# Units of 128 steps of two batches in the second chunk, an early first 32 steps, and a re-costed order

## The chip, the cores and the metric

The kernel runs on one core of one Trainium2 chip. The metric is the device time of one execution in microseconds (us), lower is better.

## The reference

The input x has 4 batches (B) of 1024 time steps (T) and 256 channels (C), all float32. Two layers follow each other, and each is wrapped as x + layernorm(layer(layernorm(x))).

```
layer 1:  px = xn @ W_state^T + b_state ; g = sigmoid(xn @ W_gate^T + b_gate)
          state = tanh(px[t] + state)   one step after the other, 1024 steps
          out[t] = g[t] * state
layer 2:  h = rms(xn) ; q, k = rms per head (16 heads of 16), v = h @ wv^T
          causal softmax attention over 1024 keys, @ wo^T, added (channels 64 to 255)
          router over 4 experts, the two best weighted ; experts of width 512
          (gelu MLP, gated silu MLP, four-layer gelu MLP, bottleneck gelu MLP)
```

So a position can enter layer 2 only when the serial recurrence has reached it, and its attention needs the keys and values of all earlier positions of its batch.

## The kernel before

**Head.** The input is normalised in eight pieces of 128 steps of all four batches (`xin`, `hst` statistics, `hsc` scaling, `htr` transposes, `hcp` copy, then `hpx0` and `hpx1`, the products with the two weights; `hout0` adds the bias and writes PX, from which the recurrence reads; `hgt` and `hout1` make the gate). The first recurrence step waits for `hout0` of piece 0.

**Recurrence.** Each step is one add on POOL (`sadd`) and one tanh on ACT (`stanh`) over 128 partitions x 8 elements, put ahead of all other work of these engines. Four chunks of 256 steps are held in two PX buffers.

**Units.** Layer 2 is cut into 16 units of 256 positions, four to a chunk. `tiles_of_time` says which. In the first chunk a unit holds 128 steps of two batches, so that units 0 and 1 can start after 128 steps. In the other three chunks a unit holds 256 steps of one batch. A unit goes through: gating and layernorms (`pgate`, `ptr`, `pln`, `pu`), projections (`qh` to `vm`), keys and queries (`kh`, `kt`, `qq`, `qt`), the maxima of its scores (`mxm` on PE, `mxr` on DVE), scores with exp (`sc`, `ex`, causal mask `msk` on POOL outside the first chunk, by a matmul of a mask in it), the product with the values (`av`), output projection and router, and the experts (`up`, `dn`). float32 products are split in high and low parts of the matmul type.

Keys go to DRAM (`ktd`) and values too (`vd`); each is stored in four transfers, one to a group of four heads (`kst`, `vst`), and read back by group for the maxima (`ktm`) and the scores (`kts`, `vl`).

**Order.** `arrange()` lists every operation with its engine, an assumed duration, an assumed latency, its predecessors and a due time (`START` of the unit plus `AT` of the stage). `Plan.run` simulates the five engines and, at each free moment of an engine, takes the ready operation with the lowest due time; `STAY` adds a penalty to an operation that needs another table of ACT or another tiling mode of PE. The order so found is written out as a fixed instruction list for each engine, with semaphores between. The assumed durations are only used for this; the chip runs the fixed lists.

Of the kernel before, what the change touches and what calls it, by code (L numbers as in the profile page):

```python
# [16 lines left out]
NU = NCH * B  # L17
NT = 2 * B
HEADS, HD = 16, 16
KR = 64  # L20
NV = 17
VG = 4 * NV + 15
M0 = 64
# [25 lines left out]
HOP = 0.06  # L49
DRAIN = 0.25  # L50
# [4 lines left out]
WINDOW, LOW, HIGH, FRESH = 3.413, 0.38, 0.75, 80.0  # L55

STALL = {"wsh": 0.3, "wsp": 0.45, "gll": 0.45, "kh": 0.12, "pgate": 0.15, "qq": 0.06, "hsc": 0.05, "fin": 0.05, "pln": 0.03, "pu": 0.03}
STAY = {"pe": 18.5, "act": 7.0}

START = (114.6, 163.8, 192.7, 269.5, 332.7, 421.8, 507.9, 597.9, 743.8, 801.4, 926.0, 996.4, 1096.7, 1187.3, 1295.6, 1383.6)  # L60
AT = {"piece": (-65.1, 79.3, 93.0, 117.5),
      "post": (73.5, 53.5, -11.6, 4.0),
      "prep": (-32.9, -50.6, -75.5, -31.9),
      "value": (-168.0, 5.7, -122.1, -102.7),
      "key": (-92.9, -70.4, 23.2, -60.9),
      "query": (-70.1, -15.7, -105.7, -9.8),
      "max": (-55.3, -48.9, -46.0, -51.3),
      "maxima": (1.8, 4.8, 14.5, 33.1),
      "bound": (97.6, -38.5, 63.2, 74.1),
      "score": (20.8, 39.5, 20.4, 48.1),  # L70
      "scores": (18.6, 9.7, 15.8, 8.7),
      "av": (18.9, -22.6, 2.7, 0.5),
      "merge": (36.4, -20.4, -11.9, 0.7),
      "out": (-203.1, 8.4, -74.1, -92.8),
      "gate": (-58.6, -112.8, -61.9, -36.5),
      "l1": (38.7, 246.6, 204.8, 191.9),
      "e0up": (141.5, 167.2, 99.3, 296.6),
      "l2": (241.4, 262.9, 274.5, 274.1),
      "e0dn": (304.8, 265.3, 456.7, -58.1),
      "e1": (248.8, 254.1, 341.0, 226.9),  # L80
      "l3": (253.5, 307.5, 179.0, 266.6),
      "e3dn": (182.7, 315.9, 233.6, 257.0),
      "e1dn": (285.7, 322.0, 304.5, 354.3),
      "l4": (216.1, 314.5, 172.6, 308.5),
      "e3up": (250.0, 261.2, 290.1, 275.3),
      "e3out": (240.7, 251.3, 293.6, 381.5),
      "fin": (203.7, 196.0, 239.1, 437.5)}


class Plan:  # L90
# [21 lines left out]
    def run(self):  # L112
# [15 lines left out]
        while True:  # L128
# [4 lines left out]
            for e in ready:  # L133
# [19 lines left out]
                if e == "pe":  # L153
                    us *= 2.0 if slow else 1.0
                    t0, t1 = now, now + us
                    while t0 < t1:
                        w = int(t0 / WINDOW + 1e-9)
                        t = min(t1, (w + 1) * WINDOW)
                        streamed[w] += t - t0
                        t0 = t  # L160
# [53 lines left out]
def tiles_of_time(u):  # L214


    c, b = divmod(u, B)
    return [(2 * (u % 2) + i, u // 2) for i in range(2)] if c == 0 else [(b, 2 * c + i) for i in range(2)]


def keys_before(u):

    if u < B:
        return [w for w in (u - 2, u) if w >= 0]
    c, b = divmod(u, B)
    return [b // 2, 2 + b // 2] + [B * k + b for k in range(1, c + 1)]


def key_blocks(u):
    return u // 2 + 1 if u < B else 2 * (u // B) + 2  # L230


def jobs_of(u):

    return [(g, (0, 1)) for g in range(4)] if u < 2 * B else [(g, (pl,)) for g in range(4) for pl in range(2)]
# [13 lines left out]
def arrange():  # L249
# [10 lines left out]
    for i, w in enumerate(("x0", "bs", "bg", "x1", "q", "k", "v", "wo", "gw", "n1", "n2", "qn", "kn")):  # L260
        add("sp", ("wl", w), 0.35, 20.0 + 3 * i, lat=4.0)
# [5 lines left out]
    for i, w in enumerate(PIECES):  # L267
        free = [("wsp", PIECES[i - 4])] if i >= 4 else [("hpx0", 2 * NCH - 1), ("hpx1", 2 * NCH - 1)]
        d = AT["piece"][0] + AT["piece"][1] * i
        add("sp", ("wl", w), 0.35, d, *free, lat=4.5)  # L270
        add("dve", ("wsh", w), 0.43, d, ("wl", w))
        add("dve", ("wsp", w), 0.7, d, ("wsh", w), take={"W": (("wst", w),)})
        add("sp", ("wst", w), 0.35, d, ("wsp", w), lat=3.0)
    for w in DOWNS:
        add("sp", ("wdd", w), 0.35, 80.0, lat=6.0)


    for n in range(2 * NCH):
        c, s = divmod(n, 2)
        d = 6.0 * n  # L280
        add("sp", ("xin", n), 0.35, d, *([("htr", n - 2, 3)] if n >= 2 else []), lat=3.5)
        add("dve", ("hst", n), 3.75, d, ("xin", n))
        for i in range(4):
            add("dve", ("hsc", n, i), 0.42, d, ("hst", n))
            add("pe", ("htr", n, i), 0.22, d, ("hsc", n, i), *([("htr", n, i - 1)] if i else [("ident",)]), mode="128",
                take={"P2": (("hcp", n),), "xnT": (("hpx0", n), ("hpx1", n))} if i == 0 else None, lat=DRAIN)
        add("dve", ("hcp", n), dve(1024), d, ("htr", n, 3))
        for gate in range(2):
            staged = gate == 1 or c >= 2
            add("pe", (f"hpx{gate}", n), 3.45, d + 8 * gate, ("hcp", n), ("wl", "x1" if gate else "x0"), mode="128",  # L290
# [5 lines left out]
            else:  # L296
                add("dve", ("hout0", n), 1.4, d, ("hpx0", n), ("cbx", 0))
            if staged:
                add("sp", ("hsv", n, gate), 0.35, d + 9, (f"hout{gate}", n), lat=3.0)
# [12 lines left out]
    for c in range(2, NCH):  # L312
        add("sp", ("pxl", c), 0.4, 0.0, *[("hsv", 2 * c + s, 0) for s in range(2)], ("stanh", L * (c - 1)),
            *[("pgate", 4 * (c - 2) + b) for b in range(B)], lat=8.0)
# [3 lines left out]
    for u in range(NU):  # L318
# [6 lines left out]
        add("sp", ("gl", u), 0.35, d - 20, ("hsv", rows[0][1], 1), ("hsv", rows[1][1], 1), ("wsp", "v"), lat=3.0, take={"G": (("ptr", u),)})  # L325
        add("sp", ("xl", u), 0.35, d - 20, ("ptr", u), lat=3.0, take={"XR": (("x1st", u), ("pu", u))})
# [7 lines left out]
        add("sp", ("x1st", u), 0.35, d, ("pln", u), lat=2.5)  # L334
# [14 lines left out]
        add("sp", ("vst", u), 0.8, d, ("vc", u), lat=3.7)  # L349
# [1389 lines left out]
```

## Time and profile before

| what | value |
|---|---|
| median of three runs | 1585.9 us (1583.05 to 1587.18) |
| profiled execution, its own time | 1589.69 us |
| its span, first to last instruction | 1588.0 us |
| mean granted TensorE clock | 0.933 |
| busy: PE, DVE, ACT, POOL | 88%, 69%, 60%, 20% |
| DMA engines, mean share | 56.6% |

PE is the TensorE matmul row, PEld its weight loads, DVE is VectorE, ACT is ScalarE, POOL is GpSimd, SPq is the queue on which SyncE issues DMAs. The granted clock is a share of 2.4 GHz: 0.5 is the 1.2 GHz level.

### The profile page before, as it was taken

What the parts mean: (1) busy time and instruction counts of PE and PEld (TensorE: products, weight loads), DVE (VectorE), ACT (ScalarE), POOL (GpSimd) and SP (SyncE); (2) the same over time, 40 slices, a digit from 0 to 9 for tenths busy, and PEclk for the clock granted to TensorE, in tenths of its full rate; (3) what the DMA queues carried; (4) which work ended last, traced back from release to release, by engine and by line L of the source; (5) the groups of instructions that cost most, each with busy time, mean ns of one, the idle gap of its engine ahead of it and who ended that gap; (6) DMA issues with size and microseconds to landing.
All of it is one profiled execution on the core that took longest, in us unless ns stands there. A gap on an engine that the chain in (4) does not pass through costs nothing. (4 is left out here: it accounts for less than half of the span.)

```text
span 1588.0 us, 33694 instructions
## 1 busy us (share of the span) xinstructions
PE 1403.0 (88%) x12320; PEld 1108.8 (70%) x12320; DVE 1098.6 (69%) x2916; ACT 952.3 (60%) x2092; POOL 319.2 (20%) x1146
## 2 busy tenths in 40 slices
PE   6915679999979799998998999999999999999997
PEld 3404567889867568688885577876686667857697
DVE  7776577553886975858888569786788777773342
ACT  2535465675556777775555673538546676468941
POOL 3343333223333323232332110001000010000000
PEclk9956578999998999899998899999999999999999
DMA  5585336754675545546656455665656657556343
GB/s 170 147 285 151 112 103 195 217 152 142 181 227 184 184 138 169 184 125 201 204 177 191 150 161 168 223 193 153 205 178 207 202 170 216 180 189 202 123 144 112
DMA packets 244276, 278.54 MB, mean 175 GB/s; under 512 B 37136, under 2 KB 167696, under 8 KB 243856
## 3 DMA queue, kind: packets, MB, share of 16 engines
q1 hardware_dynamic: 244112, 276.39, 56.6%
q8 instruction: 99, 1.62, 0.4%
q14 instruction: 65, 0.53, 0.1%
HBM read 234.18 MB, written 43.45 MB: 175 GB/s over the span
## 5 line engine op out<-in xcount | busy, mean ns | idle before, releaser
L1702 POOL TENSOR_TENSOR AD<-PX 128x8 f32<-128x8 f32 x1023 | 250.4, 245 | 553.3 <-ACT PX L928 537.3
L928 ACT ACTIVATE PX<-AD 128x8 f32<-128x8 f32 x1023 | 219.3, 214 | 232.0 <-POOL AD L1702 229.8
L996 ACT ACTIVATE work<-PS 128x1024 f32<-128x1024 f32 (+1 forms) x312 | 288.7, 960 | 79.5 <-PE PS L1042 77.8
L1501 DVE TENSOR_REDUCE mx<-PS 128x2 f32<-128x1024 f32 (+3 forms) x256 | 256.7, 1020 | 81.0 <-PE PS L1042 79.9
L1042 PE MATMUL PS<-work,vlx 128*32 128x256 f32 (+2 forms) x2816 | 240.6, 381 | 18.3 <-ACT work L996 7.5
L1042 PE MATMUL PS<-EP,u_e_l 128*128 128x256 f32 x1024 | 199.4, 289 | 6.9 <-DVE EP L1367 4.5
L1709 POOL TENSOR_SCALAR_AFFINE_SELECT work<-work 128x512 f32<-128x512 f32 x96 | 63.8, 674 | 638.1 <-ACT work L996 637.9
L1042 PE MATMUL PS<-WB,work 128*128 128x192 f32 x1024 | 181.2, 330 | 3.6 <-ACT work L1021 1.3
L1021 ACT ACTIVATE work<-PS 128x512 f32<-128x512 f32 x176 | 104.2, 596 | 132.7 <-PE PS L1042 131.2
L1042 PE MATMUL PS<-EP,WB 128*128 128x256 f32 x640 | 182.3, 285 | 0.0
L1042 PE MATMUL PS<-KT,QT 64*128 64x512 f32 (+3 forms) x768 | 151.9, 434 | 27.8 <-DVE mx L1501 12.9
L1042 PEld LDWEIGHTS PS<-EP,u_e_l 128*128 128x128 f32 x1024 | 164.0, 192 | 14.8 <-issue 10.3
L1042 PEld LDWEIGHTS PS<-WB,work 128*128 128x128 f32 x1024 | 164.9, 190 | 10.0 <-issue 4.0
L1042 PE MATMUL PS<-XF,WB 128*128 128x256 f32 x576 | 163.5, 284 | 0.0
L1042 PEld LDWEIGHTS PS<-work,vlx 128*32 128x32 f32 (+1 forms) x2816 | 87.6, 115 | 103.3 <-issue 49.6
L1042 PE MATMUL PS<-QT,KT 64*128 64x256 f32 (+1 forms) x1344 | 142.7, 315 | 15.9 <-ACT work L996 7.1
L1042 PEld LDWEIGHTS PS<-QT,KT 64*128 64x128 f32 x1344 | 99.9, 193 | 66.3 <-issue 45.6
L1042 PEld LDWEIGHTS PS<-KT,QT 64*128 64x128 f32 x768 | 72.8, 197 | 75.6 <-issue 27.1
L1042 PEld LDWEIGHTS PS<-EP,WB 128*128 128x128 f32 x640 | 124.3, 194 | 0.0
L1501 DVE TENSOR_REDUCE mxb<-PS 128x2 f32<-128x256 f32 (+3 forms) x128 | 104.7, 818 | 14.4 <-PE PS L1042 14.1
L1042 PEld LDWEIGHTS PS<-XF,WB 128*128 128x128 f32 x576 | 111.2, 193 | 0.1
L1021 ACT ACT_TABLE_LOAD x58 | 74.4, 1283 | 53.3 <-PE PS L1042 52.6
(170 smaller groups left out, 2345.8 us busy)
## 6 DMA issues: line engine op xcount, KB each, us to landing
KT<-ktd SPq DMA_DIRECT2D x112, 512.0 KB, 4.8
WB<-wlo_e_l SPq DMA_DIRECT2D x160, 256.0 KB, 3.0
WB<-wlo_e_up SPq DMA_DIRECT2D x64, 256.0 KB, 3.0
ktd<-KTs SPq DMA_DIRECT2D x128, 128.0 KB, 2.2
WB<-wlo_e_w SPq DMA_DIRECT2D x64, 256.0 KB, 2.9
WB<-wdn_e_down SPq DMA_DIRECT2D x64, 192.0 KB, 2.7
KT<-ktd SPq DMA_DIRECT2D x48, 256.0 KB, 3.5
KT<-ktd SPq DMA_DIRECT2D x32, 384.0 KB, 4.1
```

The source lines that it names most:

```text
L928: eng.activation(cur, AD[n % 2], ACT.Tanh).then_inc(of(*key), 1)
L996: eng.activation(pt[:, :, :, q0:L], two("sc", *a).rearrange("p a (l q) -> p a l q", l=2)[:, :, :, q0:L], ACT.Exp).then_inc(of(*key), 1)
L1021: eng.activation(half_of(hidden(u, name), h), one("up", u, name, h), ACT.Gelu).then_inc(of(*key), 1)
L1042: return eng.matmul(o, l, r, start=start, stop=stop, skip_group_check=skip)
L1501: eng.tensor_reduce(o, two("mxm", *a)[:, :, 0:w], AX, ALU.max, negate=True).then_inc(of(*key), 1)
L1702: eng.tensor_tensor(AD[n % 2], PX[c % 2][:, :, :, t], PX[(n - 1) // L % 2][:, :, :, (n - 1) % L], ALU.add).then_inc(of(*key), 1)
L1709: eng.affine_select(out=p, in_=p, compare_op=ALU.is_ge, fill=0.0, base=0, pattern=[[0, 2], [0, 2], [1, 128]], channel_multiplier=-1).then_ ...
```

## The change

1. **Second chunk.** `tiles_of_time` gives units 4 to 7 (`u < PAIRS`, with PAIRS = 8) 128 steps of two batches, as the first chunk had. Units 4 and 5 hold steps 256 to 383, units 6 and 7 steps 384 to 511. Their scores (`sc`) and value products (`av`) are issued per batch on 128 columns where one instruction had 256, their loads (`gl`, `ktm`, `kts`, `vl`) are two transfers each, score keys are loaded in portions of two blocks, and the mask on POOL covers a whole 128x1024 tile once instead of two 128x512 tiles.
2. **Head.** The first 32 steps of the four batches go ahead as a piece of their own (`xinf`, `hstf`, `hscf`, `htrf`, `hcpf`, `hpxf`, `houtf`), 128 rows. Piece 0 is loaded as 32-step rows, by four transfers for the first part and four for the rest; the rest of piece 0 then has 384 columns in `hpx0`.
3. **Stores.** The keys of a unit's half and the values of a unit are each stored in one transfer; `ktd` and `vd` lose their group axis, so a load of values reads 332 bytes for each key block and partition where it read the blocks as one run.
4. **Order.** Nearly all `START` and `AT` values, the assumed durations and latencies of DMAs and of `sadd`, HOP, DRAIN, the clock model's thresholds, STALL, and STAY (PE 18.5 to 24.2, ACT 7.0 to 0.9) are new. The lists of instructions of every engine therefore come in another order.

```diff
+PAIRS = 2 * B
+VW = HEADS * NV + 15
-HOP = 0.06
-DRAIN = 0.25
+HOP = 0.04
+DRAIN = 0.18
-STAY = {"pe": 18.5, "act": 7.0}
+STAY = {"pe": 24.2, "act": 0.9}
...
-    return [(2 * (u % 2) + i, u // 2) for i in range(2)] if c == 0 else [(b, 2 * c + i) for i in range(2)]
+    return [(2 * (u % 2) + i, u // 2) for i in range(2)] if u < PAIRS else [(b, 2 * c + i) for i in range(2)]
...
+def blocks_of_load(u):
+    return 2 if u < PAIRS else 4
...
+    add("sp", ("xinf",), 1.4, -20.0, lat=3.5)
+    add("dve", ("hstf",), 2.3, -20.0, ("xinf",))
+    add("dve", ("hscf",), 0.42, -20.0, ("hstf",))
+    add("pe", ("htrf",), 0.25, -20.0, ("hscf",), ("ident",), mode="128",
+        take={"P1": (("hcpf",),), "xnT": (("hpx0", 0), ("hpx1", 0))}, lat=DRAIN)
+    add("dve", ("hcpf",), dve(256), -20.0, ("htrf",))
+    add("pe", ("hpxf",), 0.9, -20.0, ("hcpf",), ("wl", "x0"), mode="128", take={"P1": (("houtf",),)}, lat=DRAIN)
+    add("dve", ("houtf",), 0.62, -20.0, ("hpxf",), ("wl", "bs"))
...
-        px = [("hout0", 2 * c + t // 128)] if c < 2 else [("pxl", c)]
+        px = [("houtf",)] if n < 32 else [("hout0", 2 * c + t // 128)] if c < 2 else [("pxl", c)]
-            add("pool", ("sadd", n), 0.20, -1000.0, ("stanh", n - 1), *px)
+            add("pool", ("sadd", n), 0.235, -1000.0, ("stanh", n - 1), *px)
...
-            add("sp", ("kst", u, s), 1.0, d, ("kc", u, s), lat=2.5)
+            add("sp", ("kst", u, s), 0.65, d, ("kc", u, s), lat=2.9)
...
+                elif kind == "xinf" or key == ("xin", 0):
+                    for b in range(B):
+                        x = A["L0_attn_x"][b, 0:128, :].rearrange("(i t) d -> t i d", t=32)
+                        i = slice(0, 1) if kind == "xinf" else slice(1, 4)
+                        eng.dma_start(half(0)[32 * b:32 * b + 32, i, :], x[:, i, :]).then_inc(of(*key), 16)
...
-                    for g in range(4):
-                        eng.dma_start(ktd[b, g, :, :, 128 * t:128 * t + 128],
-                                      plain(KTs[:, 2 * g:2 * g + 2, :])).then_inc(of(*key), 16)
+                    eng.dma_start(ktd[b, :, :, 128 * t:128 * t + 128], plain(KTs)).then_inc(of(*key), 16)
...
-                        eng.dma_start(vl[:, 0:n, :], vd[u % B, g, :, 0:n, :]).then_inc(of(*key), 16)
+                        eng.dma_start(vl[:, 0:n, :], vd[u % B, :, 0:n, 4 * NV * g:4 * NV * g + VG]).then_inc(of(*key), 16)
...
-                            if c:
+                            if u >= PAIRS:
                                 ins = mm(ps[:, par, 256 * pl + q0:256 * pl + 256],
...
                             else:
                                 for i in range(2):
                                     ins = mm(ps[:, par, 256 * pl + 128 * i:256 * pl + 128 * i + 128],
...
+                    if u < PAIRS:
+                        p = piece(1024 * place[("sc", *a), "PT"], 1024).rearrange("p (n q) -> p n q", q=128)
+                        eng.affine_select(out=p, in_=p, compare_op=ALU.is_ge, fill=0.0, base=0, pattern=[[0, 8], [1, 128]],
+                                          channel_multiplier=-1).then_inc(of(*key), 1)
+                        continue
```

## Rows read from the trace of the kernel before

**Rows 1.** The page, busy us, share of the span, instructions of each engine.
```profile
PE 1403.0 (88%) x12320; PEld 1108.8 (70%) x12320; DVE 1098.6 (69%) x2916; ACT 952.3 (60%) x2092; POOL 319.2 (20%) x1146
```
**Rows 2.** Busy time by stretch: stretch, length, engines, clock, DMA share, GB/s.
```profile
84.00:103.00 19.00, 0.00 (x0) 0.00 (x0) 13.85 (x27) 6.32 (x30) 9.46 (x29) 0.50 0.99 334
...
280.00:400.00 120.00, 116.46 (x1174) 107.37 (x1173) 59.43 (x213) 80.24 (x212) 31.65 (x131) 0.97 0.56 170
400.00:600.00 200.00, 174.74 (x1514) 138.72 (x1513) 161.87 (x406) 132.21 (x354) 64.86 (x241) 0.92 0.60 183
...
920.00:1560.00 640.00, 611.10 (x5766) 475.47 (x5767) 436.48 (x1033) 389.91 (x488) 34.30 (x52) 1.00 0.59 183
```
**Rows 3.** Busy time of line 928 (the recurrence's tanh) up to two times.
```profile
0.00:285.00 285.00, 82.52 (x384) 0.77 0.56 167
0.00:402.00 402.00, 109.56 (x512) 0.83 0.56 168
```
**Rows 4.** Timeline of the head: start, us, engine, line, operation, tiles.
```profile
0.80 0.99 SPq L799 DMA_DIRECT2D UU<-in_L_attn_x  x2
1.84 0.51 SPq L745 DMA_DIRECT2D vlx<-in_L_attn_W_state  x1
4.70 1.41 DVE L1319 BATCH_NORM_STATS2 st<-UU 128x6 f32<-128x256 f32 x4 [4.70 <-DMA UU<-in_L_attn_x]
13.45 1.22 DVE L1388 COPY work<-PS 128x1024 f32<-128x1024 f32 x1
14.81 5.66 PE L1042 MATMUL PS<-work,vlx 128*128 128x512 f32 x8 [3.83 <-DVE work L1388]
22.29 1.40 DVE L1402 TENSOR_SCALAR PX<-PS,bx 128x512 f32<-128x512 f32 x2
23.73 0.22 ACT L925 ACTIVATE PX<-PX 128x8 f32<-128x8 f32 x1 [21.64 <-DVE PX L1402]
```
**Rows 5.** DMA issues of the whole kernel: count, KB each, us from issue to landing.
```profile
ktd<-KTs SPq DMA_DIRECT2D x128, 128.0 KB, 2.2
...
vlx<-vd SPq DMA_DIRECT2D x16, 332.0 KB, 3.6
...
UU<-in_L_attn_x SPq DMA_DIRECT2D x8, 512.0 KB, 5.0
...
vlx<-vd SPq DMA_DIRECT2D x16, 41.5 KB, 2.0
...
vlx<-in_L_attn_W_state SPq DMA_DIRECT2D x1, 256.0 KB, 5.0
```
**Rows 6.** Timeline of PE at the head's end and unit 0's start.
```profile
77.71 2.74 PE L1042 MATMUL PS<-work,vlx 128*128 128x512 f32 x6
103.10 1.11 PE L1045 MATMUL PS<-ident,G 128*128 128x128 f32 x4 [22.65 <-DVE G L1417]
```
**Rows 7.** Timeline of PE in scores and value products at full clock.
```profile
292.21 0.67 PE L1042 MATMUL PS<-QT,KT 64*128 64x128 f32 x8
292.81 0.64 PE L1042 MATMUL PS<-work,vlx 128*32 128x128 f32 x16
...
487.08 0.98 PE L1042 MATMUL PS<-QT,KT 64*128 64x256 f32 x12 [0.26 <-issue]
491.96 0.64 PE L1042 MATMUL PS<-work,vlx 128*32 128x256 f32 x8 [0.87 <-ACT work L996]
498.73 0.74 PE L1042 MATMUL PS<-QT,KT 64*128 64x256 f32 x8
```
**Rows 8.** Waits of PE in the whole kernel: us in total, times, longest.
```profile
PE PS L1042 <- ACT work L996: 15.3, 32, 1.2
...
PE PS L1042 <- DMA KT<-ktd: 12.8, 7, 4.7
```
**Rows 9.** Groups of ACT by shape: busy us, mean ns, idle before.
```profile
L1021 ACT ACT_TABLE_LOAD x58 | 74.4, 1283 | 53.3 <-PE PS L1042 52.6
L996 ACT ACT_TABLE_LOAD x50 | 64.2, 1283 | 11.3 <-PE PS L1042 10.5
```

More of the change, by code:

```diff
@@ new lines @@
+AT = {"piece": (-82.6, 62.8, 35.7, 89.6),
+      "post": (113.7, 24.8, 56.9, 25.0),
+      "prep": (-91.8, 19.8, -86.0, -54.9),
+      "value": (-268.5, 54.9, -16.8, -117.0),
+      "key": (-126.6, -92.8, 26.5, -121.6),
+      "query": (-72.1, 57.6, -83.2, -41.0),
+      "max": (-148.5, -85.8, -55.2, -50.8),
+      "maxima": (0.3, 21.9, 9.4, 36.4),
+      "bound": (118.4, -125.7, -38.2, 32.8),
+      "score": (3.7, 54.3, 9.0, 42.7),
+      "scores": (10.4, 3.4, 14.3, 8.8),
+      "av": (23.9, -30.2, 0.8, 8.3),
+      "merge": (33.7, -46.4, -16.6, -24.7),
+      "out": (-312.4, 67.8, -107.3, -134.2),
+      "gate": (-1.8, -69.7, -76.0, -112.8),
+      "l1": (47.6, 399.5, 139.5, 205.7),
+      "e0up": (78.8, 157.4, -22.0, 303.3),
+      "l2": (259.7, 290.5, 208.6, 442.6),
+      "e0dn": (358.7, 332.4, 460.1, -51.1),
+      "e1": (263.2, 220.4, 302.2, 273.2),
+      "l3": (249.2, 295.8, 169.8, 300.4),
+      "e3dn": (179.0, 276.7, 255.4, 319.3),
+      "e1dn": (295.9, 313.2, 359.6, 336.0),
+      "l4": (285.8, 308.1, 231.7, 333.0),
+      "e3up": (184.1, 281.9, 279.6, 341.1),
+      "e3out": (126.5, 311.0, 319.8, 392.4),
+      "fin": (313.2, -29.7, 225.2, 594.0)}
@@ L395, in arrange @@
+            for h in range((nkb + nb - 1) // nb):
+                lastkb = min(nb * h + nb - 1, nkb - 1)
+                add("sp", ("kts", u, g, h), 1.1 if u < PAIRS else 0.55, dg - 5, *keys, *([("kts", *prior["kts"])] if "kts" in prior else []), lat=1.4 + 0.72 * min(nb, nkb - nb * h), take={"KT": (("sc", u, g, lastkb),)})
                 prior["kts"] = (u, g, h)
             for kb in range(nkb):
-                r = kb - 2 * c if c else kb - u // 2 - 2
-                mask = c == 0 and kb == u // 2
@@ L937, in _ @@
                     act.wait_ge(*done("hpx1", n))
-                    eng.activation(dst[:, m, 128 * b:128 * b + 128], two("hpx1", n)[:, m, 128 * b:128 * b + 128], ACT.Tanh,
-                                   bias=bx[:, 2 + m:3 + m], scale=0.5).then_inc(of(*key), 1)
+                    eng.activation(dst, src, ACT.Tanh, bias=bx[:, 2 + m:3 + m], scale=0.5).then_inc(of(*key), 1)
                 elif kind == "pcp":
@@ L1054, in _ @@
                         pe.wait_ge(*x)
-                if kind == "htr":
+                if kind == "htrf":
+                    pe.wait_ge(*done("ident"))
+                    pe.wait_ge(*done("hscf"))
+                    for kc in range(2):
+                        ins = tr(one(*key)[:, 128 * kc:128 * kc + 128], half(0)[:, 0, 128 * kc:128 * kc + 128])
+                    ins.then_inc(of(*key), 1)
+                elif kind == "htr":
                     n, i = a
-                    ps = two("htr", n, 0)
+                    first = 0 if n else 1
+                    ps, col = two("htr", n, first), 128 * (i - first)
                     pe.wait_ge(*done("ident"))
```

270 lines of the change are left out of this document (147 added, 123 removed).

## The prediction

> **What bounds the kernel now.** I read the page's engine shares first. PE is busy for 1403.0 of 1588.0 us, DVE for 1098.6, ACT for 952.3 and POOL for 319.2 [rows 1]. No engine but PE can be the bound of the whole, so the question is where PE's 185 idle us lie. The stretches answer it [rows 2]. From 920 to 1560 us PE is busy 611.1 of 640 us at clock 1.00: 28.9 us idle, 4.5%. From 280 to 400 it is busy 116.5 of 120. From 400 to 600 it is busy 174.7 of 200, 25.3 us idle, and the granted clock is 0.92: a sixth of that stretch ran at the 1.2 GHz level, which with full use costs up to 0.08 x 200 = 16 us more. And in the head's shadow, 84 to 103 us, PE does nothing at all at clock 0.50, while DMA is full (0.99).
>
> The timelines and counts tell why. The empty stretch ends with unit 0's first transposes at 103.10, after 22.65 us of waiting [rows 6], because unit 0 needs 128 recurrence steps and the recurrence starts only at 23.73 [rows 4]. That is (102.2 - 23.7) / 127 = 0.618 us a step, with the head's gate work between. The second dip follows step 511: the recurrence's tanh has run 512 times by 402 us (the last step of the second chunk) and 384 times by 285 us [rows 3]. All four units of the second chunk become ready at 402 together. Before that, 280 to 400, DVE is busy only 59.4 of 120 us; after it, 400 to 600, 161.9 of 200, four fifths of the time [rows 2]. So DVE has slack while PE is full, and is crowded when PE starves. Past 920 the recurrence is over and PE is simply loaded: a microsecond that PE loses or saves early shows in full at the end.
>
> **The head.** Now: two loads are issued in 0.99 us, so 0.50 each, the data come at 4.70, W_state is issued at 1.84 and lands 5.0 later at 6.8, the copy of the transposes ends at 14.67, eight products of 512 columns run until 20.5, and the bias add, queued on DVE behind the statistics of piece 2, ends at 23.7 [rows 4, 5]. After: SP first issues four transfers for 32 rows each, four for the rest of piece 0, and one for piece 1, 9 x 0.50 = 4.5 us. The first rows are there at 0.8 + 2.0 + about 2.2 (nearest row: 2.0 for 41.5 KB [rows 5]) = 5.0. DVE then needs a quarter of the statistics (0.35), the small chain up to the scale (about 1.9, my estimate from four statistics in 1.41 and the 8.75 us between statistics and copy [rows 4]) and one scaling, to 7.6; two transposes and a copy of 256 columns (0.45 from 1.22 for 1024) end near 8.9. But W_state is now issued at 0.8 + 4.5 = 5.3 and lands at 10.3, and this is the later input. Four products of 128 columns take about 1.1 (5.66 / 8 = 0.71 for 512, a quarter each, plus drain), and two quarter-size adds 0.6. Start of the recurrence: 12.1 instead of 23.7, 11.6 earlier. Cheaper small DMAs would give 11, dearer ones 13.5.
>
> Is piece 0's rest in time? 32 steps at 0.54 to 0.62 end at 29 to 32. The rest needs DVE from 12.0: statistics, scaling, copy (0.97), products of 384 columns (0.75 x 5.66 = 4.2) and adds, 25 to 26 even with piece 1's statistics between. So step 32 doesn't wait, with some 3 us to spare; where DVE takes two other pieces first (3.7 us each) the stall is up to 5.
>
> The rest of the head moves the other way. Its products start near 21 instead of 14.81 and save 1.4, and it is PE's string that ends at 80.45 now [rows 4, 6]; it will end near 85, and unit 0's buffer waits until the last gate piece is stored, 4 us on: 89 to 90. Step 127 comes at 12.1 + 127 x 0.618 = 90.6. Both fit: unit 0 starts on PE at 92 instead of 103.1. The weight pieces that fill DMA at 84 to 103 start 5 later and collide with unit 0's loads; I give 1 us for it. Term: **-10** (bounds -12 and 0).
>
> **Two batches to a unit, 128 steps.** The area of the scores stays: 4 groups x (2 x 3 + 2 x 4) = 56 blocks of 2 x 128 positions, against 4 x 4 x (3 full + 1 half) = 64 blocks, 48 of them full. What grows is the instruction count of `sc`, 4 to a block before and 8 after. Rows: 12 instructions of 256 columns take 0.98, eight take 0.74, so 0.24 for a block of four when streamed [rows 7]. Eight of 128 columns take 0.60 until the next group starts, entry included; about 0.45 streamed. Before 64 x 0.24 = 15.4, after 56 x 0.45 = 25.2: +10. If blocks come alone, 64 x 0.43 (0.74 less 0.24 less the tail) = 27.5 against 56 x 0.60 = 33.6: +6. Term **+8**; ends 0 (cost by columns alone) and 56 x 0.60 - 15.4 = +18. The value products take 0.64 both as 8 x 256 and as 16 x 128 [rows 7]: 0. Exp tiles lose some halves, POOL masks the same area: 0, covered by engines with idle time; without cover 1 us.
>
> The Trainium skill, "TensorE: Matmul & The Clock Gate", section "Back-to-back issue gap", gives the isolated gap as columns / 2.4 plus 2.5 ns; by it four pairs of 128 cost what two pairs of 256 do, and the term would be 0, the sum 8 lower. The rows above speak against it (0.60 for eight narrow ones against 0.24 for four wide ones), and the same section's larger figure for streams of load and matmul, about 81 ns at 128 columns, agrees with them: 8 x 81 = 0.65.
>
> **Loads.** Each key block is now fetched for two batches: maxima 8 MB to 14 MB over the four units, scores the same, values 2.7 to 4.7, together +14 MB. At 183 GB/s for a share of 0.60 [rows 2] all engines move 305 GB/s, so this is 46 us of DMA spread over 280 to 600, share 0.58 to 0.72. Keys are waited for by PE 12.8 us in all in 7 waits [rows 8]: term **+2** (0 to +8). Transfers issued: about 25 more for each of four units, 9 fewer for each of 16 from the joined stores, about 40 fewer in sum. A joined store of keys moves 512 KB; four of 128 KB land 2.2 after issue, one of 512 KB in up to 5.0 [rows 5], but its issue is 0.6 instead of four times that: 4.1 against up to 5.6, 0 taken, ends -1 and +5. The values read by 332-byte runs: 1024 runs in one load of 332 KB, which lands in 3.6 now, and 128 such runs land in 2.0 [rows 5]. Two buffers lie ahead of PE, and a group of the late units has eight exps of 1 us; so a load of 5 or 6 us is hidden: 0. Without that cover 32 loads x 1.5 = 48, which is why I name it below.
>
> The Trainium skill, "DMA: Bandwidth & Descriptors", section "Specifications", asks for at least 512 bytes to a descriptor for the full rate; 332-byte runs are under it. By it the loads of values cost more DMA time; no row of this kernel shows a large load in such runs, and the sum without cover would be the 48 us above.
>
> **Earlier units.** Units 4 and 5 become ready at step 383, 285 us (273 with the lead), and 6 and 7 at 402 (391). Half of the DVE work that now crowds 400 to 600 can begin in 280 to 400, where DVE idles half of the time. What is there to win is the excess of 400 to 600 over the late stretch: 25.3 - 4.5% of 200 = 16, plus the clock, up to 16 x 0.87 = 14, near 30. I take half, since the maxima and scores still meet PE's other waits and the earlier exps slow the recurrence: **-14** (-30 to 0).
>
> **The new order.** All lists change. The old costs gave 0.35 to a load's issue where the trace has 0.50 [rows 4]; the new are closer, so PE's waits should not grow: **-2**, ends -12 and +27 (third rival).
>
> **Sum.** -10 + 8 + 2 - 14 - 2 = -16. The profiled execution took 1589.7 with a span of 1588.0, so 1574 and 1572 for it; the median of the runs shown, 1585.9, lies 3.8 below that execution, so the median goes to **1570**.
>
> **Rivals.**
> 1. *The dip goes away wholly.* Lead 12, dip 28, scores +8: 1585.9 - 32 = 1554. For it: DVE at four fifths right after step 511 and at half before. Against: PE's waits there are many small ones.
> 2. *Price and lead cancel.* The units start earlier, but DVE and ACT are then busier under the first chunk's experts and the dip merely moves: -10 + 8 + 2 = 0, 1586. For it: ACT is already busy 80.2 of 120 at 280 to 400.
> 3. *More table loads, slower.* The penalty for changing ACT's table falls from 7.0 to 0.9, so exps and gelus are interleaved more. Now 50 + 58 loads of 1.283 us [rows 9]. With 42 more, 54 us of ACT; PE waits behind exps for 15.3 already [rows 8]; half of it on PE's path gives +27: 1597. It decides against the change from about 33 more loads (33 x 1.283 / 2 = 21). Against: the planner charges 1.28 for a load itself.
> 4. *Cost by columns alone* (the formula weighed above): 1562. The rows are against it.
> 5. *The lead isn't had*: step 32 waits for piece 0's rest, or the later end of the head holds unit 0 until 102: 1580.
>
> **How the numbers follow.** Forecast 0.40 (1560 to 1581), rivals 1 to 5: 0.16, 0.17, 0.17, 0.04, 0.06. Within 0.3% is 1581.1 to 1590.7. Faster: 0.39 + 0.16 + 0.04 + 0.05 and 0.04 of rival 2 = 0.68. Same: 0.11 of rival 2, 0.02 of rivals 3 and 5 and the forecast's edge = 0.13. Slower: 0.02 + 0.17 = 0.19. The range leaves out the outer half of rival 1 and of rival 3: 1552 to 1597.
>
> **What would show it.** First tanh at 11 to 13; no gap of the recurrence at step 32; PE's first transposes of unit 0 at 91 to 93; the clock still low to about 200. In 400 to 600 (shifted by 10) PE idle below 20 us at a clock of 0.95 or more, and DVE above 65 in 280 to 400. 64x128 score matmuls at 0.45 to 0.6 for eight. Table loads near 116 in all. I am wrong if loads pass 150, if values land after 6 us and PE waits for them, or if PE's idle past 600 grows by over 10.

## The result and the profile after

The kernel after takes **1612.8 us** (median of 4 executions, 1611.59 to 1617.57), the kernel before 1584.5 beside it (1579.01 to 1587.18). The ratio is 1.0189, 95% interval 1.0154 to 1.0224: **slower by 28 us**, clear of noise; whether it is more than 2% the interval leaves open. Forecast were 1570, within 1552 to 1597. The profiled execution took 1613.42, its span is 1611.4, the mean granted clock 0.923 (before 0.933).

The engine line of the page, then the stretches, both of after; columns as in [rows 1, 2].

```profile
PE 1430.6 (89%) x12904; PEld 1152.8 (72%) x12904; DVE 1098.0 (68%) x2931; ACT 954.8 (59%) x2086; POOL 309.5 (19%) x1130
```
```profile
84.00:103.00 19.00, 9.15 (x23) 3.94 (x21) 6.97 (x14) 9.80 (x43) 7.23 (x25) 0.81 0.74 212
280.00:400.00 120.00, 111.25 (x1084) 98.81 (x1084) 81.61 (x296) 82.44 (x196) 24.84 (x108) 0.90 0.60 178
400.00:600.00 200.00, 184.13 (x1794) 162.58 (x1792) 138.48 (x368) 125.67 (x338) 59.33 (x221) 0.93 0.69 209
600.00:920.00 320.00, 289.33 (x2756) 242.84 (x2760) 223.08 (x562) 206.18 (x537) 96.90 (x360) 0.92 0.61 188
920.00:1560.00 640.00, 610.77 (x5768) 468.88 (x5765) 437.99 (x1032) 386.69 (x492) 35.74 (x56) 0.98 0.59 180
```

The stretch from 600 to 920 of before, which [rows 2] left out:

```profile
600.00:920.00 320.00, 296.96 (x2599) 238.80 (x2597) 234.88 (x641) 207.44 (x514) 88.88 (x319) 0.94 0.56 174
```

Read them with [rows 2] beside them. From 400 to 600 PE's idle time fell from 25.3 to 15.9 us, and from 280 to 400 VectorE works 81.6 us instead of 59.4. The dip behind step 511 was there and became smaller, as forecast. But from 280 to 400 PE itself does less (111.3 against 116.5, clock 0.90 against 0.97). And between 600 and 920, where the units are those of before, PE is busy 289.3 instead of 297.0 at a lower clock.

The recurrence first. These are the counts of its tanh up to steps 383, 511 and 1023 in after, then to step 1023 in before:

```profile
0.00:311.20 311.20, 82.22 (x383) 0.80 0.56 168
0.00:431.50 431.50, 109.55 (x511) 0.84 0.58 174
0.00:911.20 911.20, 219.25 (x1023) 0.88 0.61 185
```
```profile
0.00:864.10 864.10, 219.29 (x1023) 0.89 0.58 176
```

The recurrence starts 8 us earlier, has lost this lead at step 255 (190 us, before 189), and is 27 us behind at step 383, where before had 384 by 285 us [rows 3]. The head of after, its deciding rows (VectorE, the first tanh, PE's end of the head and first transposes of unit 0, and SyncE's last gate store):

```profile
8.54 1.41 DVE L1383 BATCH_NORM_STATS2 st<-UU 128x6 f32<-128x256 f32 x4 [1.98 <-DMA UU<-in_L_attn_x]
...
12.21 0.42 DVE L1450 COPY work<-PS 128x256 f32<-128x256 f32 x1
...
14.86 0.61 DVE L1465 TENSOR_SCALAR PX<-PS,bx 128x128 f32<-128x128 f32 x2 [1.19 <-PE PS L1089]
```
```profile
15.50 0.22 ACT L970 ACTIVATE PX<-PX 128x8 f32<-128x8 f32 x1 [13.43 <-DVE PX L1465]
```
```profile
84.60 7.46 PE L1089 MATMUL PS<-work,vlx 128*128 128x512 f32 x17
100.72 1.08 PE L1092 MATMUL PS<-ident,G 128*128 128x128 f32 x4 [8.66 <-DMA gd<-work]
```
```profile
96.16 0.53 SPq L850 DMA_DIRECT2D gd<-work  x1
```

The early piece's transposes were done before 8 us, but in VectorE's list the statistics of piece 1 stand ahead of its copy: VectorE waited 1.98 us for their data, worked on them, and the copy came at 12.21. The head's products end at 92.06, not 85; the last gate store is issued at 96.16, and unit 0 starts at 100.72, not 92 (before 103.10 [rows 6]).

PE's waits and ACT's table loads in after (columns as in [rows 8, 9]):

```profile
...
PE PS L1089 <- ACT work L1043: 13.9, 25, 2.6
PE PS L1089 <- issue: 13.1, 7, 7.7
...
PE PS L1092 <- DMA gd<-work: 8.7, 1, 8.7
PE PS L1089 <- DMA KT<-ktd: 7.0, 2, 4.3
PE PS L1089 <- DMA QT<-MT: 6.5, 3, 3.6
```
```profile
L1068 ACT ACT_TABLE_LOAD x59 | 75.7, 1283 | 39.5 <-PE PS L1089 38.7
...
L1043 ACT ACT_TABLE_LOAD x46 | 59.0, 1283 | 12.2 <-PE PS L1089 11.7
```

Neither keys nor exps are waited for longer than before, and the table loads are 118 in all (116). PE's three longest waits, all for VectorE, come to 19.3, 16.4 and 15.0 us, in before to 24.1, 20.2 and 16.6. No single wait is to blame.

**One account for all runs.** PE is busy for 89% of the span, so I split its time in two, from its matmul records and the record of the granted clock. *Work* is busy time less half of what lay at the 1.2 GHz level, which is what the work takes at the full level. *Lost* is the rest up to its last matmul: idle time and that half. In us:

| kernel | work | lost by 280 | by 600 | by 920 | at the end |
|---|---|---|---|---|---|
| before | 1335 | 127 | 171 | 212 | 245 |
| after | 1337 | 122 | 171 | 225 | 266 |

Before 68 and in after 93 us of the lost time are the half level. PE spent 216 us at that level in before (136 busy) and 252 in after (187 busy). So the 24 us between the two traces are 21 of lost time and 2.5 of work, and all 21 are lost **behind 600 us**; 15 of them are the lower clock, 6 idle time. By 600 us after is only level because 10 us less idle time stand against 10 us more at the half level; over the whole kernel its idle time is 4 us shorter than before's (173 against 177) and its half level costs 25 us more.

### The profile page after: what moved, and what is told of

The parts are those of the page before. It is cut to its first block, busy times and chain, and to the rows that moved or that the text cites. A ratio compares the mean times of both kernels' runs of the same rounds, so it can differ in the third digit from the quotient of the medians.

```text
span 1611.4 us, 34855 instructions
## 1 busy us (share of the span) xinstructions
PE 1430.6 (89%) x12904; PEld 1152.8 (72%) x12904; DVE 1098.0 (68%) x2931; ACT 954.8 (59%) x2086; POOL 309.5 (19%) x1130
## 4 chain that ended last, share of the span: by engine, by line
PE 69%; DVE 9%; DMA 8%; ACT 7%; issue 4%; SPq 2%; POOL 1%; ACTq 0%; DVEq 0%; POOLq 0%
PE PS L1089 64%; ACT work L1043 3%; PE PS L1092 3%; PE PS L1191 2%; DMA ktd<-KTs 2%; DMA WB<-wlo_e_l 1%; DVE mx L1586 1%; DMA UU<-in_L_attn_x 1%; ACT L1043 1%; POOL AD L1789 1%; ACT PX L973 1%; DVE st L1383 1%; SPq L903 1%; DMA KT<-ktd 1%; DMA WB<-wdn_e_down 1%
## 5 line engine op out<-in xcount | busy, mean ns | idle before, releaser
L1789 POOL TENSOR_TENSOR AD<-PX 128x8 f32<-128x8 f32 x1023 | 244.8, 239 | 615.3 <-ACT PX L973 607.5
L1089 PE MATMUL PS<-work,vlx 128*32 128x128 f32 (+3 forms) x3208 | 243.8, 363 | 19.9 <-DVE work L1450 5.4
L1089 PE MATMUL PS<-EP,u_e_l 128*128 128x256 f32 x1024 | 194.9, 284 | 3.9 <-DMA WB<-wlo_e_l 2.0
L1089 PE MATMUL PS<-WB,work 128*128 128x192 f32 x1024 | 188.6, 339 | 9.6 <-DMA WB<-wdn_e_down 4.5
L1089 PEld LDWEIGHTS PS<-WB,work 128*128 128x128 f32 x1024 | 172.5, 197 | 14.9 <-issue 7.8
L1089 PE MATMUL PS<-QT,KT 64*128 64x128 f32 (+1 forms) x1536 | 153.2, 314 | 28.7 <-issue 8.2
L1089 PEld LDWEIGHTS PS<-work,vlx 128*32 128x32 f32 (+1 forms) x3208 | 105.5, 119 | 102.0 <-issue 54.1
L1089 PEld LDWEIGHTS PS<-QT,KT 64*128 64x128 f32 x1536 | 115.2, 201 | 83.1 <-issue 58.0
L1801 POOL TENSOR_SCALAR_AFFINE_SELECT work<-work 128x512 f32<-128x512 f32 x64 | 40.8, 651 | 598.6 <-ACT work L1043 598.6
L1089 PE MATMUL PS<-XF,u_e_w 128*128 128x256 f32 x512 | 106.7, 295 | 3.3 <-DMA WB<-wlo_e_w 2.3
```

What stands on the lines that cost most here:

```text
L1089: return eng.matmul(o, l, r, start=start, stop=stop, skip_group_check=skip)
L1789: eng.tensor_tensor(AD[n % 2], PX[c % 2][:, :, :, t], PX[(n - 1) // L % 2][:, :, :, (n - 1) % L], ALU.add).then_inc(of(*key), 1)
L1801: eng.affine_select(out=p, in_=p, compare_op=ALU.is_ge, fill=0.0, base=0, pattern=[[0, 2], [0, 2], [1, 128]], channel_multiplier=-1).then_ ...
```

## The experiments

Each comparison is made with executions of the kernel before on the same chip (medians 1585 to 1589). Since these medians differ by 4 us, runs are best compared by their ratios; 0.001 is 1.6 us. Two words: a *list* is the order of every engine's instructions, and *its plan* is the span that `arrange()` gives it.

**Parts of the change at before's own list.** b_store joins the stores, b_narrow splits each wide score matmul of the second chunk in two.

```diff
-                    for g in range(4):
-                        eng.dma_start(ktd[b, g, :, :, 128 * t:128 * t + 128],
-                                      plain(KTs[:, 2 * g:2 * g + 2, :])).then_inc(of(*key), 16)
+                    eng.dma_start(ktd[b, :, :, 128 * t:128 * t + 128], plain(KTs)).then_inc(of(*key), 16)
```
```diff
+                                for q1 in ((0, 128) if c == 1 and q0 == 0 else (q0,)):
+                                    q2 = q1 + 128 if c == 1 else L
```

> The kernel before with the joined stores alone: keys and values each in one transfer, values read back in 332-byte runs; every engine's order is that of before. If the stores and the short runs carry the loss, this is slower by 8 us or more and vlx loads of 332 KB land in over 5 us instead of 3.6. If the loss lies in TensorE's clock and in the order, it is within 3 us of before and PE's waits for vlx stay near 0.

> The kernel before with the score products of units 4 to 7 cut into two of 128 columns each, 192 more matmuls, same order. If the price of a narrow matmul is its issue (0.60 us for eight against 0.24 for four), PE's work grows by 48 x 0.21 = 10 us and the time by 5 to 10 us. If columns alone count, the time stays within 2 us. If narrow matmuls were the reason of the low clock, the time at the 1.2 GHz level in 400 to 700 us would also grow from 48 us by 20 or more.

b_store: 1571.9 us, ratio 0.9913 (0.9897 to 0.993). Joined stores gain 13 us, where I had 0. Its engine line, the wait for keys (12.8 in [rows 8]) and the stretch from 600 to 920:

```profile
PE 1394.2 (89%) x12320; PEld 1102.6 (70%) x12320; DVE 1098.5 (70%) x2916; ACT 951.3 (61%) x2092; POOL 317.4 (20%) x1146
```
```profile
PE PS L1040 <- DMA KT<-ktd: 5.7, 4, 3.5
```
```profile
600.00:920.00 320.00, 300.52 (x2710) 241.73 (x2709) 241.55 (x677) 217.23 (x520) 87.03 (x312) 0.96 0.59 179
```

SyncE issues 977 transfers for 433 us in all instead of 1121 for 542, the large loads of keys (512 KB) land in 4.1 us instead of 4.8, and half of the wait for keys goes. PE's idle time falls by 9 us and the half level costs 7 less. Neither of the two expectations (8 us slower or more, or within 3) was met.

b_narrow: 1595.1 us, ratio 1.0066 (1.0029 to 1.0103), +10 us. Score matmuls by width, two lines of before and two of b_narrow:

```profile
L1042 PE MATMUL PS<-QT,KT 64*128 64x256 f32 x960 | 107.6, 321 | 12.4 <-ACT work L996 5.1 <-DMA KT<-ktd 4.3 <-DVE mx L1501 1.8
...
L1042 PE MATMUL PS<-QT,KT 64*128 64x128 f32 x384 | 38.2, 299 | 3.5 <-ACT work L996 2.0 <-DMA KT<-ktd 1.4
```
```profile
L1042 PE MATMUL PS<-QT,KT 64*128 64x256 f32 x768 | 85.8, 321 | 8.1 <-ACT work L996 5.3 <-DMA KT<-ktd 1.9 <-DVE mxb L1503 0.8
L1042 PE MATMUL PS<-QT,KT 64*128 64x128 f32 x768 | 70.2, 300 | 6.9 <-DMA KT<-ktd 2.1 <-DVE mx L1503 1.9 <-ACT work L996 1.8
```

The 321 and 300 ns are the time of one matmul from its start to its end, and neighbours overlap; the price is in the busy time before them. 192 wide matmuls took 107.6 - 85.8 = 21.8 us of PE, the 384 narrow ones in their place 70.2 - 38.2 = 32.0, that is 114 ns for 256 columns and 83 ns for 128. Half the width costs nearly three quarters, and the split 10 us. Half-level time did not grow (205 us).

**Is the clock to blame?** (Theory C of the expectations.) b_warm and a_warm put matmuls whose result nobody reads into the waits that the plan of before and of after has on PE; a_fill and s_fill put them only where the profile of after, and of b_store, showed PE idle for over 0.5 us. The code is that of a_fill.

```diff
+                if key in FILL:
+                    pe.wait_ge(*done("consts"))
+                    spare = one(*key) if (key, "P1") in place else two(*key)[:, 0, :]
+                    for _ in range(FILL[key]):
+                        mm(spare[:, 0:256], identb, pick.rearrange("p a b -> p (a b)"), True, True)
```

> The kernel before with filler matmuls (bf16, 256 columns, into the bank that the next operation is about to use) in those waits of TensorE that the order's own plan shows as longer than 0.8 us, some 1100 of them; outputs unchanged, order unchanged. If the clock is what the waits cost, the time at the 1.2 GHz level falls from 216 us to under 130 and the kernel gains 8 to 25 us. If the waits themselves cost and not the clock, it is within 3 us of before, or slower because fillers stand before real work.

> The changed kernel with the same fillers in its planned waits over 0.8 us, some 930 matmuls. Clock theory: PE was busy 186.6 us at the 1.2 GHz level against 136.4 before, that is 25 us of the 28 lost; with fillers the time at that level falls from 252 us to under 150 and the kernel comes to 1575 to 1595. If the loss is in transfers, in narrow scores or in waits, it stays above 1603.

> Kernel after, with 486 matmuls of 256 columns added whose result nobody reads, 52 us of TensorE work, put only where the profile of after showed TensorE idle for over 0.5 us behind 170 us (53 places, 78.6 us idle), 70% of each. Output unchanged. Theory C (after is slower because TensorE spent 252 us at the 1.2 GHz level instead of 216, with 187 instead of 136 us of work in it, which is 25 us of its 28): time at that level falls to 160 to 200 us, most fillers stand in idle time, time 1592 to 1603 us. Theory S (the half level is a follower of the idle time; filling it removes the level but not the waits, and part of the fillers delays real work): level falls too, time 1608 to 1618 us.

> Kernel before with joined stores (1571.9 us) with 418 matmuls of 256 columns added whose result nobody reads, put only where its profile showed TensorE idle for over 0.5 us behind 170 us (55 places, 68.3 us idle), 70% of each. Output unchanged. Theory C (half of the 61 us that the lower clock costs is won back and fillers stand in idle time): 1556 to 1566 us. Theory S (the filler's own time on TensorE pays back what the clock gives, as in after, where 42 us of clock were won for 41 us of TensorE's time): 1567 to 1577 us.

| run | us | ratio (95%) | work | lost | us at 1.2 GHz |
|---|---|---|---|---|---|
| b_warm | 1597.8 | 1.0081 (1.0056 to 1.0106) | 1462 | 128 | 66 |
| a_warm | 1614.7 | 1.0188 (1.0151 to 1.0225) | 1447 | 158 | 105 |
| a_fill | 1607.7 | 1.0152 (1.0111 to 1.0193) | 1400 | 203 | 154 |
| s_fill | 1575.3 | 0.9931 (0.9904 to 0.9958) | 1389 | 176 | 120 |

a_fill, PE alone, the two stretches where after had clock 0.90 and 0.92:

```profile
280.00:400.00 120.00, 112.25 (x1161) 0.99 0.59 179
...
600.00:920.00 320.00, 294.72 (x2883) 0.96 0.60 184
```

The clock comes back and the time doesn't: a_fill wins 42 us of clock and 22 of idle time and spends 62 of work on it. In b_warm 127 us of work were added for 117 us of lost time. So the level rises when the pauses are filled, and filling them costs what it brings or more; what the clock alone is worth, without such matmuls, no run shows. a_fill's 5 us lie within the intervals. Theory C fell in all four.

**Does the lead of the recurrence count?** (Theory P says that it does, theory O that PE's work and list set the time.) b_head is b_store plus the early piece, put ahead of every list; a_headB is after with VectorE's and PE's head in the order of before behind the early piece; a_nohead is after without the piece. All other operations keep their order.

```diff
+    R['sp'] = [('xinf',)] + R['sp']
+    R['pe'] = [('htrf',), ('hpxf',)] + R['pe']
+    R['dve'] = [('hstf',), ('hscf',), ('hcpf',), ('houtf',)] + R['dve']
```

> Kernel before with joined stores (1571.9 us when timed alone) plus only the early piece of 32 steps, put ahead of all else on SyncE, VectorE and TensorE; every other operation keeps the order that it has in the kernel before, and the recurrence is ahead of them as before. Theory P (the recurrence sets the time up to about 870 us, so what it gains is kept): first tanh at 11 to 14 us, steps 255 and 1023 earlier by about 10 us than in the run with joined stores alone (1023 at 840 instead of 850), time 1558 to 1565 us. Theory O (what TensorE has to do, at the clock granted, sets the time; a lead of the recurrence is met by the same list of work): step 127 earlier by 8 to 10 us, lead of the recurrence kept or lost, time 1569 to 1578 us. If the longer head also holds the first unit: first transposes of unit 0 at 105 to 108 instead of 103, time up to 1582 us.

> Kernel after, with VectorE's and TensorE's operations of the head in the order of the kernel before behind the early piece (its copy and product no longer stand behind the statistics of piece 1); all else in after's order. Theory P: the recurrence starts at 12 instead of 15.5 us, its lead of 3 us is kept to step 1023 (907 instead of 910.7), time 1609 to 1612 us (after: 1612.8). Theory O: step 127 is 2 to 4 us earlier, the time within 4 us of 1612.8, either side.

> Kernel after without the early piece of 32 steps: piece 0 is made whole, as in the kernel before; the rest of every list keeps after's order. Theory P (the lead of 8 us is worth its size): first tanh at 24 us, step 1023 at 915 to 920, time 1619 to 1624 us. Theory O (the early piece is worth nothing or costs, since TensorE's clock and list set the time): time 1605 to 1616 us.

| run | first tanh | step 127 | step 1023 | us | ratio (95%) |
|---|---|---|---|---|---|
| b_store | 23.4 | 101.3 | 850 | 1571.9 | 0.9913 (0.9897 to 0.993) |
| b_head | 11.7 | 86.3 | 836 | 1590.6 | 1.0026 (1.0005 to 1.0047) |
| after | 15.5 | 93.0 | 911 | 1612.8 | 1.0189 (1.0154 to 1.0224) |
| a_headB | 12.3 | 84.8 | 886 | 1619.2 | 1.0215 (1.0175 to 1.0255) |
| a_nohead | 26.0 | 98.3 | 905 | 1628.9 | 1.0295 (1.0246 to 1.0344) |

b_head on ACT and PE:

```profile
11.66 0.22 ACT L1103 ACTIVATE PX<-PX 128x8 f32<-128x8 f32 x1 [9.57 <-DVE PX L1599]
```
```profile
108.39 1.12 PE L1225 MATMUL PS<-ident,G 128*128 128x128 f32 x4 [23.06 <-DVE G L1636]
```

With the head in order the recurrence starts at 11.7 to 12.3, the 12.1 of the forecast, and keeps a lead of 14 us over b_store to its end. The kernel is 19 us slower for it. Unit 0 starts at 108.4 instead of 103, since the head has more to do and step 127, at 86, was not what it waited for. PE has lost 8 us more than in b_store by 280 us and 16 more at the end, beside 4 us more work. The planner had seen this: its span grows by 18 us, from 1599 to 1617. In a_headB the recurrence ends 24 us earlier than in after, unit 0 starts at 95.0 instead of 100.7, and nothing is gained. In after's list, which was searched with the piece, taking it out costs 16 us, although unit 0 then starts at 99.5 and step 1023 comes 5 us earlier. So neither the recurrence's end nor the start of the first unit sets the time, and theory P's chain fell. Theory O did not foretell the size either: b_head was to take at most 1582 us, a_headB at most 1617 and a_nohead 1616, and all three took more. The same piece costs 19 us in one list and is worth 16 in another.

**The order.** b_recost is b_store with another list only: the new assumed durations, and due times searched for them.

```diff
-HOP = 0.06
-DRAIN = 0.25
+HOP = 0.04
+DRAIN = 0.18
...
-            add("sp", ("wr", u, name, h, k), 0.35, d, *([("wr", *prior["wr"])] if "wr" in prior else [("wst", w) for w in PIECES]),
-                *([] if name in UPS else [("wdd", name)]), lat=4.0, take={"W": (until,)})
+            add("sp", ("wr", u, name, h, k), 0.39, d, *([("wr", *prior["wr"])] if "wr" in prior else [("wst", w) for w in PIECES]),
+                *([] if name in UPS else [("wdd", name)]), lat=2.7, take={"W": (until,)})
```

> Structure of the kernel before with joined stores (1571.9 us with before's order); only the order is new: the assumed durations, latencies and clock rule of the change, and due times searched anew for them (planned span 1608 us, by the same durations before's own order has 1630). Neither paired units nor early piece. Theory L (a new order by the new durations costs what the change lost, wherever it is applied): time 1590 to 1615 us, with 1.2 GHz time above the 202 us of before's order. Theory N (the order is neutral or good, paired units or early piece are to blame): time 1560 to 1580 us.

It takes 1610.1 us, ratio 1.0157 (1.0096 to 1.0219): **38 us more than b_store with the same work** (only four table loads and a few semaphore instructions differ), without paired units and without the early piece. Its due times and penalties (`STAY` 20.3 and 16.0) were searched for whole units, so this prices a list of the same making, not after's own. Its stretches from 400 on and its waits, and the two of b_store that answer:

```profile
400.00:600.00 200.00, 169.79 (x1425) 137.28 (x1423) 149.59 (x383) 122.30 (x374) 70.47 (x276) 0.87 0.57 174
600.00:920.00 320.00, 295.49 (x2649) 242.06 (x2646) 235.93 (x631) 219.02 (x515) 85.94 (x309) 0.96 0.59 177
```
```profile
PE PS L1075 <- DVE G L1449: 30.3, 2, 29.8
PE PS L1072 <- ACT work L1026: 22.8, 35, 4.5
PE PS L1072 <- DVE mx L1533: 22.0, 37, 2.7
...
PE PS L1072 <- DMA WB<-wdn_e_down: 12.3, 6, 6.0
```
```profile
PE PS L1040 <- DVE mx L1499: 16.3, 22, 2.5
PE PS L1040 <- ACT work L994: 15.6, 30, 1.3
```

PE waits for exps 22.8 us instead of 15.6, for the maxima 22.0 instead of 16.3, for unit 0's gate 30 instead of 24, and 12.3 for reloaded weights, a wait not among b_store's thirteen longest. 254 us are at the half level (b_store 202). Of the 43 us of lost time that it has over b_store, 21 are idle time and 22 the half level; 21 had come by 600 us. The loss is spread thin.

The other lists separate structure, durations and search. a_olddues is after with before's due times; a_newcost2 is after searched a second time; a_whole is after with `PAIRS = B`, searched anew for it; a_oldcost2, a_oldcost3 and a_whole_old are the same with the old assumed durations, b_oldcost2 is b_store with its old durations and a new search.

Theory D of the expectations says that the new durations, with their shorter hand-overs, are what costs.

> Kernel after with the due times and penalties (START, AT, STAY) of the kernel before; structure, early piece, joined stores and assumed durations stay as in after. The planner gives this list of work a span 30 us longer than after's (1598 against 1568 us). Theory N (the new due times brought a real gain of some size): time 1620 to 1650 us. Theory L (the 30 us exist only in the planner: its durations and clock are not exact to such a degree, and a list chosen for them among thousands loses that on the chip): time 1590 to 1613 us.

> Kernel after with the second chunk's units of 256 steps of one batch again (no narrow scores or value products, 192 matmuls fewer each), early piece, joined stores and new durations kept, due times searched anew for this structure (planned span 1593 us, 25 more than after's). If the paired units are what costs (the narrow matmuls 10 us, and their dips in chunk 2): 1590 to 1603 us, lost time of TensorE by 280 us 127 or more, less than after's between 280 and 600. If the order is: 1605 to 1640 us, with the loss behind 600 us as in after.

> Kernel after with another set of due times, searched from those of the kernel before with the new durations (planned span 1581.5 us; after's 1568.3). It says how far a second list of the same making differs. Theory D: again over its plan by 30 to 45 us: 1610 to 1627 us. If after's list was only unlucky: 1575 to 1600 us.

> Kernel after in structure (paired units, early piece, joined stores), with the assumed durations, latencies, hand-over times and clock rule of the kernel before, and due times searched for them (planned span 1588.5 us). Theory D (lists made with the new durations are what costs 38 us; with the old, longer hand-over times the lists leave slack, and the chip beats its plan, by 27 us in the kernel with joined stores): time 1560 to 1590 us, TensorE's lost time under 250 us. Theory S (any list searched anew comes out some 20 to 40 us over its plan; the durations don't matter): 1600 to 1630 us, lost time 265 to 290 us.

> Structure of the kernel before with joined stores (1571.9 us at a planned 1599), its old durations, and due times searched anew from those of after (planned span 1621.7 us). Theory D: the chip stays under the plan by 15 to 30 us, as with before's own order: 1590 to 1607 us. Theory S: at or over the plan, 1620 to 1645 us.

> A second, independent list for the structure of after by the old assumed durations (planned span 1591.8 us; the first was planned at 1588.5 and took 1595.8). Theory D (lists by the new durations come out 28 to 45 us over their plans, by the old ones near or under): 1585 to 1603 us, 10 to 28 under after. Theory S (the first was lucky): 1612 to 1635 us.

> Structure of after without the paired units (early piece and joined stores kept), by the old assumed durations, due times searched anew (planned span 1602.3 us). With a_oldcost3 and the list before it, it prices the paired units at equal making of the lists. Theory D, with the offsets of the other whole-unit lists by old durations (14 to 27 us under plan): 1575 to 1588 us, so the paired units cost 8 to 20 us. If they are neutral: 1590 to 1600 us.

| kernel | units of chunk 2 | durations | plan | us | ratio (95%) | work | lost |
|---|---|---|---|---|---|---|---|
| b_store | whole | old | 1599 | 1571.9 | 0.9913 (0.9897 to 0.993) | 1333 | 230 |
| b_head | whole | old | 1617 | 1590.6 | 1.0026 (1.0005 to 1.0047) | 1337 | 246 |
| a_whole_old | whole | old | 1602 | 1604.5 | 1.0085 (1.0051 to 1.0119) | 1329 | 270 |
| b_oldcost2 | whole | old | 1622 | 1605.7 | 1.0120 (1.0072 to 1.0168) | 1333 | 265 |
| a_whole | whole | new | 1593 | 1606.3 | 1.0142 (1.0087 to 1.0196) | 1330 | 274 |
| b_recost | whole | new | 1608 | 1610.1 | 1.0157 (1.0096 to 1.0219) | 1328 | 273 |
| a_oldcost2 | paired | old | 1589 | 1595.8 | 1.0074 (1.0040 to 1.0108) | 1345 | 239 |
| a_oldcost3 | paired | old | 1592 | 1602.3 | 1.0086 (1.0048 to 1.0125) | 1348 | 245 |
| after | paired | new | 1568 | 1612.8 | 1.0189 (1.0154 to 1.0224) | 1337 | 266 |
| a_newcost2 | paired | new | 1582 | 1620.1 | 1.0218 (1.0168 to 1.0268) | 1338 | 271 |
| a_olddues | paired | new | 1598 | 1632.0 | 1.0298 (1.0243 to 1.0354) | 1339 | 289 |

Three things follow. **The new durations cost 16 to 23 us by the ratios with paired units**: two independent lists by the old ones, 1595.8 and 1602.3, against 1612.8 and 1620.1. For paired units theory D held. With whole units the difference is 6 to 9 us by the ratios (2 to 4 in plain times), with intervals that overlap: b_oldcost2, searched anew by the *old* durations, takes 34 us more than b_store, nearly as much as b_recost. And a_whole_old (1604.5) missed the 1575 to 1588 that theory D gave it, as a_oldcost2 missed its 1590 by 6: old durations alone don't make a list beat its plan. **The paired units are neutral**: by old durations 1595.8 and 1602.3 against 1604.5, by new 1612.8 against 1606.3, with intervals that overlap in both. By old durations they save 25 to 31 us of lost time and cost 16 to 19 of work (a_oldcost2 and 3 against a_whole_old). **No new list comes near before's own**: with joined stores the newly searched ones take 1596 to 1620 us against 1571.9. After's plan was the best of all, 31 us under before's, and the chip is 45 us over it; before's list is 27 under its own. The new due times are not worthless: a_olddues, with before's, is 19 us slower than after (planned: 30).

**The stores again, in after.** a_fourst stores in four transfers, with after's lists and its layout in DRAM.

> Kernel after with keys and values stored in four transfers again (144 more issues on SyncE), every list and the layout in DRAM unchanged. In the kernel before the same step, with the layout, was worth 13 us. If the number of issues on SyncE's queue is what counts: 1620 to 1628 us, with SyncE issuing for 90 us more in all. If the layout was: 1610 to 1615 us.

1627.5 us, ratio 1.0237 (1.0191 to 1.0282): 15 us slower than after in plain times, 8 by the ratios, with intervals that just overlap. It points to the number of transfers and not the layout, but doesn't settle it. SyncE issues for 568 us against 500, 68 more where 90 were expected, and weights now come late, which they hardly did in after (`WB<-wdn_e_down` 4.5 us):

```profile
PE PS L1093 <- DMA WB<-wlo_e_l: 12.4, 4, 6.1
PE PS L1093 <- DMA WB<-wdn_e_down: 11.7, 6, 3.5
```

## Why the prediction was wrong

- **The new order, -2 (-12 to +27): the step that failed.** "The new are closer, so PE's waits should not grow." In b_recost the order alone costs 38 us, beyond the end of the bound. That a duration fits the trace better said nothing of the list: a new search by the old durations costs 34 us there too (b_oldcost2), so most of this is the leaving of before's own list, whatever the durations; with paired units the new durations add 16 to 23. I had priced the instructions of the change and given the order, which touches all 12,904 matmuls, a term of 2. The size is shown, by lists of the same making. The mechanism stays open: that PE waits where the plan counts on hand-overs which come a little late is a guess that fits b_recost's waits, and which of the new durations matters was not tried.
- **The head, -10.** Three steps of it failed. The start was 15.5, not 12.1: VectorE's list put piece 1's statistics before the early copy, which I had not derived from the due times (-20 for `hcpf`, but +6 for `hst` of piece 1, which in the plan was ready first). The head's end was 92, not 85. And the chain "lead, so earlier unit, so earlier end" doesn't hold: b_head and a_headB have leads of 14 and 24 us and end no earlier. At before's list the piece costs 19 us where the term gave 10 back. A slip besides: step 127 of before comes at 101.2, not 102.2, so a step took 0.610 us and not 0.618. The second half of rival 5, the later head holding unit 0 until 102, came true within 1.3 us.
- **The price of narrow scores, +8:** right. Score matmuls take 155.6 us instead of 145.8, b_narrow costs 10. Cost by columns alone (rival 4) is refuted: 83 ns for 128 columns, 114 for 256. The Trainium skill, "TensorE: Matmul & The Clock Gate", section "Back-to-back issue gap", has an isolated gap by which the split would be free, and about 81 ns at 128 columns for streams of load and matmul; the 83 ns of b_narrow agree with the second.
- **Loads, +2, and the 332-byte reads, 0:** right in size. Keys are waited for 7.0 us instead of 12.8, but the joined stores alone had brought this to 5.7 in b_store, so the extra loads cost about 1. The large load of values lands in 4.2 us instead of 3.6 (3.9 in b_store), and no wait for it is among PE's eleven longest. The 512 bytes that the Trainium skill, "DMA: Bandwidth & Descriptors", section "Specifications", asks for at full rate show in the landing time at most.
- **Joined stores, 0 (-1 to +5): mis-sized**, -13 us. I weighed the landing of a store against its issue and left out the queue: with 144 issues fewer on SyncE PE waits 7 us less for keys, and the large loads of keys land 0.7 us sooner.
- **Earlier units, -14:** the mechanism was right (VectorE 81.6 from 280 to 400, forecast over 65; PE idle 15.9 from 400 to 600, forecast under 20), the gain was not kept in after's list: clock 0.93 and not 0.95, and 8.8 us idle from 280 to 400 instead of 3.5. By the old durations the same structure has lost only 151 and 142 us by 600, against 171.
- **The rivals.** Table loads (rival 3) are 118: its price of 1597 was the nearest, its cause is refuted. The forecast named PE's idle time behind 600 growing by over 10 as a sign against it. Idle grew by 6, and the clock took 15 more: the sign should have been lost time.

The sum by what was measured: stores -13, narrow scores +10, and the order +38 as in b_recost give 1585 + 35 = 1620; after has 1612.8, so early piece and earlier units together are worth about -7, with the lists' scatter of some 10 us on it. This is bookkeeping and no measurement: the terms were read in different lists, and the early piece alone is worth -16 in one and +19 in another.

What stays open: why before's own list beats its plan by 27 us when lists newly searched by the same durations come out between 16 under and 10 over. Four such lists show a scatter that their plans don't explain. Paired units at before's own list were not tried either.

## What to carry to other kernels

Where fixed lists keep the bounding engine 89% busy, treat a new order as the largest term of the change, with a range of tens of us both ways, and test each part at the old list first; here that kept 13 us (b_store, 1571.9, the fastest of all that ran) which the full change buried. A planner's gain that is no larger than its usual distance from the chip is not a gain. Count the issues on a shared DMA queue, not only the landing of the transfer, and ask of a lead who waited for it.

## What the runs showed of the hardware

- In b_narrow a score matmul of 64 rows by 128 columns took 83 ns of PE's busy time, one by 256 columns 114, although one alone lasts 300 and 321 ns from start to end.
- In b_store 144 DMA issues fewer shortened SyncE's issuing by 109 us (542 to 433), 0.76 us each, and the kernel by 13. In a_fourst 144 more lengthened it by 68 us, 0.47 each: the price of an issue is not fixed.
- Packets under 512 bytes rose from 37136 to 59408 in b_store, and it was faster.
- Keeping the granted clock up with matmuls that nobody reads (0.98 in b_warm, 66 us at the 1.2 GHz level instead of 216) made the kernel 13 us slower: PE did 127 us more work and lost 117 us less.
